# Expert rows weighted by ScalarE and added to z by accumulating DMA

**Trace summary.** The page is one execution under the profiler, slowest core; times in us unless marked ns, Lnnn a source line. Parts: engine busy times, 40 slices in busy tenths (PEclk is TensorE's granted clock), DMA queues, the critical chain, the costliest instruction groups (busy, mean ns, idle before and its releaser), DMA issues. The chain is left out here.

```text
span 1470.4 us, 18354 instructions
## 1 busy us (share of the span) xinstructions
PE 1204.8 (82%) x6416; PEld 764.9 (52%) x6416; DVE 833.7 (57%) x1922; ACT 338.2 (23%) x708; POOL 513.6 (35%) x522
## 2 busy tenths in 40 slices
PE   1928898898999999999999991933999899999910
PEld 1513343354565656565565660412887788666600
DVE  7994365343778778887878761868001310333345
ACT  0101220233233332424233330022111100233310
POOL 2006777775343433444333422444000027111100
PEclk9968999898899999999999995975999999999965
DMA  9401331425646546665555765203211335588633
GB/s 359 163 23 42 85 88 60 94 45 145 152 129 173 158 130 158 177 171 138 148 134 151 133 114 172 58 0 77 62 43 28 38 121 192 162 289 306 243 106 110
DMA packets 128835, 190.30 MB, mean 129 GB/s; under 512 B 41917, under 2 KB 85613, under 8 KB 124729
## 3 DMA queue, kind: packets, MB, share of 16 engines
q1 hardware_dynamic: 100824, 119.28, 27.6%
q0 software_dynamic: 27344, 68.82, 18.1%
q10 hardware_dynamic: 576, 1.05, 0.2%
HBM read 148.11 MB, written 48.55 MB: 134 GB/s over the span
## 5 line engine op out<-in xcount | busy, mean ns | idle before, releaser
L1043 PE MATMUL summed<-prob,v_now 128*128 128x512 f32 (+1 forms) x480 | 235.8, 575 | 0.2
L704 POOL DMA_INDIRECT rec_table<-rec,row_i x167 | 168.8, 1011 | 159.6 <-issue 159.6
L1030 PE MATMUL logits_mn<-q_twice,k_both 128*128 128x512 f32 (+1 forms) x240 | 170.5, 711 | 0.4 <-ACT prob L918 0.4
L918 ACT ACTIVATE prob<-logits_mn 128x512 f32<-128x512 f32 (+1 forms) x240 | 125.2, 526 | 191.4 <-PE logits_mn L1031 189.3
L717 POOL DMA_INDIRECT feat_c<-feature_table,row_i x104 | 106.1, 1020 | 151.7 <-PE acc_ps L1077 127.3
L717 POOL DMA_INDIRECT xn_t<-feature_table,row_i x104 | 104.4, 1004 | 152.0 <-PE acc_ps L1077 127.4
L761 DVE TENSOR_REDUCE part_max<-logits_nm 128x1 f32<-128x512 f32 x150 | 102.8, 685 | 71.5 <-PE logits_nm L1006 71.5
L1557 PE MATMUL up<-yn_t_hi,w_hi 128*128 128x512 f32 (+1 forms) x360 | 129.7, 360 | 2.9 <-DVE w_lo L1756 2.9
L1557 PE MATMUL up<-yn_t_lo,w_hi 128*128 128x512 f32 (+1 forms) x360 | 129.0, 358 | 0.0
L1557 PE MATMUL up<-yn_t_hi,w_lo 128*128 128x512 f32 (+1 forms) x360 | 128.8, 358 | 0.0
L1006 PE MATMUL logits_nm<-k_both,q_twice 64*128 64x512 f32 (+1 forms) x226 | 96.5, 454 | 31.5 <-DVE part_max L761 23.7
(11 more groups left out here) (315 smaller groups left out, 2047.9 us busy)
## 6 DMA issues: line engine op xcount, KB each, us to landing
w_x<-in_experts SPq DMA_DIRECT2D x29, 1025.0 KB, 7.8
acc_table<-rec SPq DMA_DIRECT2D x208, 64.5 KB, 3.0
tok<-token_table SPq DMA_DIRECT2D x29, 256.0 KB, 7.9
q_two<-q_table SPq DMA_DIRECT2D x16, 320.0 KB
token_table<-in_x SPq DMA_DIRECT2D x2, 2500.0 KB, 17.9
k_two<-k_table SPq DMA_DIRECT2D x16, 312.5 KB
x<-in_x SPq DMA_DIRECT2D x6, 768.0 KB, 6.4
w_f<-in_sh_w SPq DMA_DIRECT2D x6, 768.0 KB, 5.1
```

The lines of the kernel that those rows point to most:

```text
L704: pool.indirect_dma_start(rec_table, bass.IndirectOffsetOnAxis(ap=row_i[:, c:c + 1], axis=0), rec[:, c, :], None, bounds_check=P * NC - 1, ...
L918: act.activation(prob[0:rows(m), k % 3, 0:n], logits_mn[k % 2][0:rows(m), 0:n], ACT.Exp).then_inc(s_pr, 1)
L1030: pe.matmul(logits_mn[k % 2][0:rows(m), 0:n], k_both[b][:, cols], q_twice[b][:, at:at + n], start=True, stop=False)
L1043: pe.matmul(summed[:, 0:n], v_now[h % NS][0:rows(m), m, :], prob[0:rows(m), k % 3, 0:n], start=(m == 0), stop=(m == NT - 1)).then_inc(s_pv, 1)
```

**Old kernel.**

| what | value |
|---|---|
| time, median of 3 runs (lowest to highest) | 1479.44 us (1474.54 to 1503.26) |
| the profiled execution: its time, its span | 1472.25 us, 1470.4 us |
| granted TensorE clock, mean | 0.902 of full speed |
| busy, share of the span: PE, DVE, ACT, POOL | 82%, 57%, 23%, 35% |
| DMA over the span | 190.30 MB, mean 129 GB/s |

**Computes.**

```python
def _L0_ffn_ref(x, ...):                                   # x: 1250 x 512 after a layer norm
    logits = ...                                           # router: two convolutions
    vals, idx = jax.lax.top_k(logits, K)                   # K = 2 of E = 10 experts for a token
    gv = jax.nn.softmax(vals, axis=-1)
    gates = jnp.zeros((N, E), x.dtype).at[jnp.arange(N)[:, None], idx].set(gv)
    h = jax.nn.elu(jnp.einsum('nd,edh->enh', x2, e_w1) + e_b1[:, None, :])
    eo = jnp.einsum('enh,ehd->end', h, e_w2) + e_b2[:, None, :]
    y = jnp.einsum('end,ne->nd', eo, gates).reshape(B, T, d)
    sh = ...                                               # shared expert: convolutions
    z = residual + y + sh
    mu = jnp.mean(z, axis=-1, keepdims=True)
    var = jnp.mean(jnp.square(z - mu), axis=-1, keepdims=True)
    return (z - mu) * jax.lax.rsqrt(var + 1e-05) * ln_g + ln_b
# the program's output: x + _L0_ffn_ref(layernorm(x))
```

**Change tried.** GpSimd puts each pick's share beside its home number, and both go to the slot by the same scatters; ScalarE's copy out of PSUM multiplies every row by its share. The tail's loads and VectorE's adds are gone: GpSimd issues 20 DMAs that add the expert rows onto z in SBUF, first all tiles of the first pick, then all of the second, each of these behind the first pick's on the same tile. VectorE starts a tile's normalisation when both have landed. SyncE only stores.

```diff
-            back = [tok, out_x]
-            home = sb("home", [P, PICKED, NT], I32)
-            home_x = sb("home_x", [P, TILES_X], I32)
+            home = sb("home", [P, PICKED, NT, 2], I32)
+            home_x = sb("home_x", [P, TILES_X, 2], I32)
+            share_x = home_x[:].bitcast(F32)
...
-            s_back = [sem(f"expert_rows_{b}_back") for b in range(XB)]
+            s_back = [sem(f"rows_of_tile_{t}_added") for t in range(NT)]
... (sync)
-                    for b in range(XB):
-                        sp.wait_ge(s_est[b], 16 * len(range(b, TILES_X, XB)))
-                    for t in range(NT):
-                        if t >= XB:
-                            sp.wait_ge(s_add, NT + 2 * (t - XB + 1))
-                        for r in range(PICKED):
-                            sp.dma_start(back[r][t % XB][0:rows(t)], expert_table[r * NP + t * P:r * NP + t * P + rows(t), :]).then_inc(s_back[t % XB], 16)
-                        if t >= XB:
-                            sp.wait_ge(s_out, t - XB + 1)
-                            sp.dma_start(out[(t - XB) * P:(t - XB + 1) * P, :], yn[:, t - XB, :]).then_inc(s_st, 16)
-                    for t in range(NT - XB, NT):
+                    for t in range(NT):
                         sp.wait_ge(s_out, t + 1)
                         sp.dma_start(out[t * P:t * P + rows(t), :], yn[0:rows(t), t, :]).then_inc(s_st, 16)
... (gpsimd, before the homes are scattered)
+                    pool.wait_ge(s_gate, 1)
+                    step(pool.tensor_copy(home[:].bitcast(F32)[:, :, :, 1], share[:]))
... (gpsimd, after the last expert tile is scattered)
+                    for b in range(XB):
+                        pool.wait_ge(s_est[b], 16 * len(range(b, TILES_X, XB)))
+                    pool.wait_ge(s_add, NT)
+                    for r in range(PICKED):
+                        for t in range(NT):
+                            if r:
+                                pool.wait_ge(s_back[t], 16)
+                            pool.dma_start(yn[0:rows(t), t, :], expert_table[r * NP + t * P:r * NP + t * P + rows(t), :],
+                                           accum_op=ALU.add).then_inc(s_back[t], 16)
... (scalar)
-                        act.copy(out_x[j % XB], up[4 + j % 2][:]).then_inc(s_eo, 1)
+                        if j == 0:
+                            act.wait_ge(s_homel, 16)
+                        act.activation(out_x[j % XB], up[4 + j % 2][:], ACT.Copy, scale=share_x[:, j, 1:2]).then_inc(s_eo, 1)
... (vector)
-                    def add(t):
-                        n = rows(t)
-                        dve.wait_ge(s_back[t % XB], 16 * PICKED * (t // XB + 1))
-                        for r in range(PICKED):
-                            dve.scalar_tensor_tensor(out=yn[0:n, t, :], in0=back[r][t % XB][0:n], scalar=share[0:n, r, t:t + 1],
-                                                     in1=yn[0:n, t, :], op0=ALU.mult, op1=ALU.add).then_inc(s_add, 1)
...
                     for t in range(NT + 4):
-                        if t < NT:
-                            add(t)
                         if 0 <= t - 1 < NT:
-                            dve.wait_ge(s_add, NT + 2 * t)
+                            dve.wait_ge(s_back[t - 1], 16 * PICKED)
                             dve.bn_stats(stats[:, t - 1, :], yn[:, t - 1, :]).then_inc(s_zs, 1)
```

More of the change, by code:

```diff
@@ L80, in layer @@
     token_table = dram("token_table", [SLOTS, D])
-    home_table = dram("home_table", [SLOTS, 1], I32)
+    home_table = dram("home_table", [SLOTS, 2], I32)
     expert_table = dram("expert_table", [PICKED * NP, D])
@@ L1321, in layer @@
                              for i in range(2))
-            back = [tok, out_x]
-            home = sb("home", [P, PICKED, NT], I32)
-            home_x = sb("home_x", [P, TILES_X], I32)
-            nowhere = sb("nowhere", [P, TILES_X], I32)
+            home = sb("home", [P, PICKED, NT, 2], I32)
+            home_x = sb("home_x", [P, TILES_X, 2], I32)
+            nowhere = sb("nowhere", [P, TILES_X, 2], I32)
+            share_x = home_x[:].bitcast(F32)
             picked = [sb(f"picked{r}", [P, NT, XE]) for r in range(PICKED)]
@@ L1466, in _ @@
                     sp.wait_ge(s_nw, 1)
-                    with nc.allow_non_contiguous_dma(reason="one number for a slot"):
-                        sp.dma_start(home_table.rearrange("(t p) o -> p (t o)", p=P), nowhere[:]).then_inc(s_nws, 16)
+                    with nc.allow_non_contiguous_dma(reason="two numbers for a slot"):
+                        sp.dma_start(home_table.rearrange("(t p) o -> p t o", p=P), nowhere[:]).then_inc(s_nws, 16)
                     sp.wait_ge(s_slot, 2)
@@ L1487, in _ @@
                     sp.wait_ge(s_home, 16 * PICKED * NT)
-                    with nc.allow_non_contiguous_dma(reason="one number for a slot"):
-                        sp.dma_start(home_x[:], home_table.rearrange("(t p) o -> p (t o)", p=P)).then_inc(s_homel, 16)
+                    with nc.allow_non_contiguous_dma(reason="two numbers for a slot"):
+                        sp.dma_start(home_x[:], home_table.rearrange("(t p) o -> p t o", p=P)).then_inc(s_homel, 16)
                     for j in range(XB, TILES_X):
@@ L1519, in _ @@
                     pool.memset(nowhere[:], PICKED * NP).then_inc(s_nw, 1)
-                    step(pool.iota(home[:], pattern=[[NP, PICKED], [P, NT]], base=0, channel_multiplier=1))
+                    step(pool.iota(home[:, :, :, 0], pattern=[[NP, PICKED], [P, NT]], base=0, channel_multiplier=1))
                     pool.iota(tile_no_i[:], pattern=[[1, TILES_X]], base=0, channel_multiplier=0).then_inc(s_iota, 1)
@@ L1541, in _ @@
                             pool.indirect_dma_start(home_table, bass.IndirectOffsetOnAxis(ap=slot_i[:, r, t:t + 1], axis=0),
-                                                    home[:, r, t:t + 1], None, bounds_check=SLOTS - 1,
+                                                    home[:, r, t, :], None, bounds_check=SLOTS - 1,
                                                     oob_is_err=False).then_inc(s_home, 16)
@@ L1546, in _ @@
                         pool.wait_ge(s_eo, j + 1)
-                        pool.indirect_dma_start(expert_table, bass.IndirectOffsetOnAxis(ap=home_x[:, j:j + 1], axis=0),
+                        pool.indirect_dma_start(expert_table, bass.IndirectOffsetOnAxis(ap=home_x[:, j, 0:1], axis=0),
                                                 out_x[j % XB], None, bounds_check=PICKED * NP - 1,
                                                 oob_is_err=False).then_inc(s_est[j % XB], 16)
+                    for b in range(XB):
[7 more added lines that the diff above has]
+                                           accum_op=ALU.add).then_inc(s_back[t], 16)
                 @block.tensor
@@ L1892, in _ @@
                             add_shared(SHARED_AT.index(j - 1))
-                    def add(t):
-                        n = rows(t)
-                        dve.wait_ge(s_back[t % XB], 16 * PICKED * (t // XB + 1))
-                        for r in range(PICKED):
-                            dve.scalar_tensor_tensor(out=yn[0:n, t, :], in0=back[r][t % XB][0:n], scalar=share[0:n, r, t:t + 1],
-                                                     in1=yn[0:n, t, :], op0=ALU.mult, op1=ALU.add).then_inc(s_add, 1)
-                            if r == 0:
-                                dve.wait_ge(s_add, NT + 2 * t + 1)
                     for t in range(NT + 4):
-                        if t < NT:
-                            add(t)
                         if 0 <= t - 1 < NT:
-                            dve.wait_ge(s_add, NT + 2 * t)
+                            dve.wait_ge(s_back[t - 1], 16 * PICKED)
                             dve.bn_stats(stats[:, t - 1, :], yn[:, t - 1, :]).then_inc(s_zs, 1)
```

**Outcome.** Run time went down by 1.5%.

| what | before | after |
|---|---|---|
| time, median (lowest to highest) | 1478.5 us of 4 runs (1474.54 to 1503.26) | 1454.98 us of 4 runs (1450.3 to 1458.84) |
| ratio to before, 95% interval | | 0.9848 (0.9806 to 0.9891) |
| the profiled execution: time, span | 1472.25 us, 1470.4 us | 1450.3 us, 1448.6 us |
| first token scatter to last expert scatter | 1199.12 to 1405.95: 206.8 us | 1194.20 to 1401.10: 206.9 us |
| tail: from the issue of the last expert scatter to the end | 64.5 us | 47.5 us |

The kernel became 1.5% faster. Of the 21.8 us between the two spans 17 are the tail's; the other 4.9 lie ahead of the first token scatter, where the change only fills wider tables for the homes. That point came between 1194 and 1209 us in seven of the eight profiles, and at 1239 us in the first one of the weighting alone, a slow run.

What follows compares the result with a forecast made beforehand. The tail bounds the end: first picks issued to about 1421, first tile landed near 1425, VectorE's ten tiles to about 1447, last store 2.7 us, span 1449 to 1450, 21 us earlier. Predicted time 1458 us, range 1442 to 1478.

Steps and rivals of the forecast that it cites:

- The tail lies wholly on the path to the end: Last 62 us, from first load of expert rows at 1408.05 to 1470.4: all of it sets the end.
- The waits of 29.6 us and the adds of 15 us go: VectorE in the tail: 29.6 us idle waiting for loads and about 15 us of adds, both gone.
- The prediction's point for that tile: First tile in the tail complete near 1425, one landing of 3 to 4 us after ten first picks, about 1421.
- GpSimd's issuing at 1.27 us a transfer sets the start of VectorE's work: Tail: accumulating DMAs issue every 1.27 us, as indirect scatters do; ten first picks take 12.7 us, to about 1421.
- After the first tile VectorE sets the pace: Tail: VectorE needs a little over 2 us a tile, ten tiles 21 to 23 us, to about 1447; last store 2.7.
- The weighting costs nothing: ScalarE's weighting copy replaces one of the same shape; GpSimd's copy of shares adds under a microsecond ahead of the experts.
- The rival, transfers handled one at a time at 4.4 us each: Tail: twenty accumulating transfers one at a time take 87 us, time about 1510 us; slower by over 2% has chance 0.09.

Runs made afterwards that it cites:

- the weighting alone: Kernel before, with shares sent to the slots and ScalarE's copy weighting rows; old tail kept, with plain adds. Ratio 0.9896 first, 0.9975 (0.9939 to 1.0011) when run again.

**Why the prediction was right in the time, and wrong in one step.**

The main cause: the change rebuilt the tail, from the last expert scatter to the end, and the tail fell from 64.5 to 47.5 us. On VectorE, whose work and waits fill the tail, the 15 us of adds are gone, and the waiting fell by 2 us, from 29.6 to 27.6. The old waits were made for the most part by SyncE's order: it issued each load of expert rows behind the store of a tile normalised just before, so VectorE waited for loads. With nothing changed but the order, loads first and stores behind, VectorE's wait was 9.7 us, the tail took 44.1 us and the kernel 0.9877 (0.9818 to 0.9935) of its old time, all adds still on VectorE. So the adds did not have to leave VectorE for a saving of this size. The changed kernel got rid of that order along with the loads, and brought a long wait of its own. Along one path the 17 us are: 20.4 saved by the order (64.5 to 44.1), 6.4 more with the adds gone and plain transfers by GpSimd, which leave out the adding (44.1 to 37.7), and 9.8 given back because the transfers accumulate (37.7 to 47.5). The middle step also changes queue and order of the transfers, so its split is no finer than that; and no run took the adds away with the old order kept, so what the adds alone are worth is not shown.

- The tail lies wholly on the path to the end: right. The stretch of the experts ahead of it took 206.8 us before and 206.9 after.
- The waits of 29.6 us and the adds of 15 us go: half right. The adds went. The waits came back as 27.6 us, 26.5 in one piece ahead of the first tile, which includes 3.5 us before the last scatter. The prediction's point for that tile, 19 us after the last scatter, makes this wait 22.5 us, 4 short.
- GpSimd's issuing at 1.27 us a transfer sets the start of VectorE's work: this step failed. GpSimd issued 18 transfers in 16.1 us, 0.9 us each and faster than forecast, but the DMA engines were over 90% busy at about 200 GB/s, so that the median transfer landed 13.2 us after its issue, where 3 to 4 had been allowed. The first tile was complete 22.9 us after the last scatter's issue, forecast 19; this is nearly all of the 4 us by which the tail came out longer than forecast. With plain transfers in the same place, the adding left out, the engines were about as busy, but the queue moved 337 GB/s in the mean, the median landing took 6.5 us and the tail 37.7 us: the accumulation slowed the queue. Starting the second pick four tiles behind the first, with the same twenty transfers, completed the first tile 9 us earlier but cut the tail by 3 us only, to 44.5.
- After the first tile VectorE sets the pace, 21 to 23 us for ten tiles, and the last store takes 2.7: right, 1424.03 to 1445.88 is 21.9 us, and 2.7 more to 1448.6.
- The weighting costs nothing: right. ScalarE's copy grew from 585 to 687 ns, and GpSimd's copy of the shares made the gap ahead of the scatters of homes 1.0 us in place of 0.3, but the stretch of the experts took the same. With the weighting alone the kernel took 0.9975 (0.9939 to 1.0011) of its old time.
- The rival, transfers handled one at a time at 4.4 us each, did not come: several were in flight, and 5.12 MB at 200 GB/s is 25.6 us. Its reason, that an adding transfer has more to do than a plain one, bears on the step that failed.

The tail was forecast 21 us shorter and came out 17 shorter. That the time, 1454.98 us against a forecast of 1458, is so near is in part luck: the medians lie 23.5 us apart, 6.5 more than the tail gives, and no step of the prediction has those. In the two profiles the stretch ahead of the first token scatter, which the change hardly touches, was 4.9 us shorter after. Over the eight profiles that stretch goes with the granted TensorE clock, whose mean in it was 0.91 of full speed in the profiles where it took 1194 to 1199 us, 0.90 at 1203, 0.89 at 1209 and 0.87 at 1239. Before and after both had 0.91, so the 4.9 us are not explained by it. The interval of the ratio, 0.9806 to 0.9891, allows 16 to 29 us and so holds the tail's 17; that the rest is chance is argued from the spread, and not shown for these runs.

The Trainium skill bears on two of these points. The Trainium skill's page "DMA: Bandwidth & Descriptors", in the section "Anatomy of one DMA — SWDGE (gpsimd) path", gives a transfer from GpSimd about 2.0 us and its bytes at 436 GB/s, which is 2.6 us for 256 KB, an estimate; the shortest plain one landed after 2.8 us and agrees, the shortest accumulating one took 4.3. The Trainium skill's page "Collectives: The Full Stack", in "The bandwidth ceiling: the fold count and why AG ≠ RS ≠ AR", says that an add in the DMA path reads two sources where a copy reads one, and so halves the rate of a ReduceScatter against that of an AllGather. The queue's packets here, 29.7 us with the add against 15.0 without for the same 5.12 MB, agree with a factor of that kind for an add onto SBUF; no run here shows the reads themselves.

**What to carry to other kernels.**

Before work is moved off an engine that waits, read on the timeline of the queue that feeds it what each load stood behind: a load queued behind a store that waits for the consumer's own result is a loop, and a few moved lines broke it here for as much as the whole change gave. An accumulating transfer frees the engine of its add but is paid on the DMA engines; price it by the queue's rate under accumulation and by when the first tile is complete, not by the cost of issuing. Where much of the program varies from run to run, compare the stretch that was changed, from one fixed instruction to the end.

**What the runs showed of the hardware.**

Transfers of 256 KB that add from HBM onto SBUF moved at about 200 GB/s with the DMA engines over 90% busy, the same ones without the add at 337 GB/s in the mean (232 to 417); for the same 5.12 MB the packets took 29.7 us of the 16 engines against 15.0. The shortest landing was 4.3 us against 2.8. Issuing one took GpSimd at least 0.85 us against 0.54. Its records, which overlap (18 in 16.1 us), grow to 4.4 us, against 0.63 for the plain ones.
